# Where the turned context of the last stage comes from: 4 instead of 6 of 12 row tiles fetched back from DRAM, 8 turned by TensorE

## The chip, the core and the metric

The kernel runs on one core of one Trainium2 chip. The metric is the device time of one execution in microseconds. Three executions of the kernel before took 1492.9, 1490.07 and 1489.76 us; the median is 1490.07 us.

## The reference, cut to what matters

The whole computation is a small network on `x` (32 batches, 56 rows, width 256) with a context `ctx` (32 x 1500 x 256): linear attention with 16 heads over the context, a mixture of 8 experts, and then the part that the change touches:

```
h = layernorm(x)                                        # 32 x 56 x 256
scores = einsum('bsd,bmd->bsm', h, ctx) / sqrt(256)     # 32 x 56 x 1500
scores = where(mask, scores, -1e30)
attn = softmax(scores)
x = x + where(any(mask), einsum('bsm,bmd->bsd', attn, ctx), 0)
x = x + bitlinear_ffn(layernorm(x))                     # silu(q(x) w1) * (q(x) w2), quantised, then w3
```

`bitlinear_ffn` rounds each row to 8-bit integers by the row's largest magnitude, and the weights to -1, 0 or 1. The scores need the context with its 256 features on the partitions (turned); the readout `attn @ ctx` needs it as it stands in memory.

## The kernel before

Every stage is written engine by engine, with semaphores and a hand-written order. The first stage (linear attention) turns every context row with VectorE and, as a by-product, stores a part of the turned rows in DRAM (`ctxT`). The second stage is the experts. The third, `attention_and_network`, is the last, and it alone is changed.

**The last stage.** It works on pairs of batches: 16 pairs `p`, two batches `h` of a pair in the two halves of 128 partitions. A batch's 1500 context rows are 12 tiles (`SC`) of 125 rows. Before the scores of a pair can be made, all 12 tiles of both batches must be there turned:

- The first `NG` tiles of each batch are turned by TensorE. One *group* is two tiles of one batch: 4 transposes into a bank of PSUM (`transpose_group`, L1709), then a copy into `ctxT[h]` by ScalarE (`copy_group`, L1915) or VectorE (L2009). Even groups belong to batch 0 of the pair, odd ones to batch 1. With `NG` = 6 there are 6 groups, 0 to 5. Groups with the same parity use the same PSUM bank, so a group's transposes wait for the copy of the group two before (`t_copied`).
- The last `NF` = 6 tiles come back from `ctxT` in DRAM by two DMAs a pair (`fetch_turned`, L1601), one for each batch, into `cT_back`. For pair 0 they are not fetched: the prologue turns them too (`transpose_head`, `copy_head`).

The scores are three parts of 4 tiles, 500 columns each (`attention_scores`, L1741, matmuls at L1778). Part 1 reads 2 tiles from `ctxT` and 2 from `cT_back`, part 2 only `cT_back`.

**The order in one pair** (`body`, one for each engine; two pairs make one turn of the hardware loop). While pair `p` is attended, the context of pair `p + 1` is turned, and the network of pair `p - 1` runs.

- TensorE: score parts 1 and 2 of `p`; group 0; first half of the network's up product (`network_up`, L1812); groups 1 and 2; the transposes of the probabilities (L1786); group 3; readout parts 0 and 1 (L1802); group 4; `network_up` second half; readout 2 and 3; group 5; the transpose of the next normalised rows (`norm_transpose`, L1738), which also waits for the gated hidden values (`h_read`); readout 4 and 5; the transposes of the rounded hidden values (`network_turn`, L1828), which wait for `hq`; score part 0 of `p + 1`; `network_down` (L1835).
- VectorE: masks the score parts and takes the maximum (L2039); copies group 1; copies probabilities (L2052); copies group 3; the gated values of half 0 (L2091, L2093); copies probabilities again (L2052); adds the experts' results (`add_experts`, L2016, L2019); the norm; gated values of half 1; the rounding of the hidden values up to `hq` (L2104 to L2110); then `add_readout` (L2062) and the next rounding.
- ScalarE: copies groups 0, 2, 4 and 5, the exponentials (L1938), tanh (L1945), and small copies.
- SyncE issues all of the stage's plain DMAs: after the scores of `p` the fetch for `p + 1`, after readout parts 1, 3 and 5 the three parts of the context of `p + 2`, the mask, and the store of the result.
- GpSimd gathers the experts' rows, expands the mask and makes the reciprocal roots.

Of the kernel before, what the change touches and what calls it, by code (L numbers as in the profile page):

```python
# [16 lines left out]
P = 128  # L17
DC = D // P
# [10 lines left out]
Q = 32  # L29
NR = P // Q  # L30
UJ = 3
UC = 2 * UJ
# [1451 lines left out]
ROUND = 1.5 * 2.0 ** 23  # L1484
Q_MAX, Q_MIN = 127.0, -128.0
CLIP = 1e-5
NF = UC
NG = SC - NF
MASKED = 1e30
ROOT_GUESS = float(0x5F3759DF)  # L1490
# [2 lines left out]
def attention_and_network(nc, mem, dram, out):  # L1493


    with ExitStack() as ctx:
# [20 lines left out]
        ctxT = [sb(f"ctxT{h}", [P, DC, SC - NF, SP_]) for h in range(2)]  # L1517
# [78 lines left out]
        @block.sync  # L1596
        def _(sp):
            def load(p, q, m):
                load_part(sp, ctx_in[q], dram["ctx_2048"][bass.ds(p * 2, 2)], m, ctx_loaded[q][m])

            def fetch_turned(p):  # L1601
                for h in range(2):
                    sp.dma_start(cT_back[h][:, :, :, :, :].rearrange("p k m c s -> p k (m c s)"),
                                 dram["ctxT"][p * 4 + 2 * h + 1].rearrange("(k p) m s -> p k (m s)", p=P)).then_inc(cT_back_loaded, 16)

            def load_mask(p, q):
                for h in range(2):
                    sp.dma_start(mask[q][h * HALF:(h + 1) * HALF, :],
                                 dram["mask_BxS2_bk0"][bass.ds(p * 2 + h, 1)].to_broadcast([HALF, S])).then_inc(mask_loaded[q], 16)

            def store(p, q):
                for h in range(2):
                    sp.dma_start(out[p * 2 + h], xs[h * HALF:h * HALF + L, p, :]).then_inc(stored[q], 16)

            def body(p, q, first, last, i=0):
                if not (isinstance(p, int) and p == NP - 1):
                    sp.wait_ge(s_done, p * 3 + 3)
                    fetch_turned(p + 1)
                if not last:
                    for m in range(PARTS):  # L1620
                        sp.wait_ge(part_read, p * PARTS + m + 1)
                        load(p + 2, q, m)
                    load_mask(p + 2, q)
                if not first:
                    sp.wait_ge(x4_ready, p)
                    store(p - 1, 1 - q)

            load_mask(0, 0)
            for m in range(PARTS):
                load(1, 1, m)  # L1630
            load_mask(1, 1)
            body(0, 0, True, False)
            with sp.Fori(0, NP // 2 - 2) as i:
                body(i * 2 + 1, 1, False, False)
                body(i * 2 + 2, 0, False, False)
            body(NP - 3, 1, False, False)
            for p in (NP - 2, NP - 1):
                body(p, p % 2, False, True)
            sp.wait_ge(x4_ready, NP)
            store(NP - 1, 1)  # L1640
            for q in range(2):
                sp.wait_ge(stored[q], NP // 2 * 32)
# [65 lines left out]
        def _(pe):  # L1708
# [13 lines left out]

            def transpose_head(n):
                h, c0 = head(n)
                if n in (0, 2):
                    pe.wait_ge(ctx_loaded[0][1 + n // 2], 32)
                if n >= 2:
                    pe.wait_ge(head_copied[n % 2], n // 2)
                for c in range(2):
                    for k in range(DC):  # L1730
                        last = nc.tensor.transpose(t_view(n)[:, c, k, :], ctx_in[0][:, h, c0 + c, k * P:(k + 1) * P],
                                                   mem["ident"][0:SP_, 0:SP_])
                last.then_inc(head_done[n % 2], 1)
# [7 lines left out]
            def attention_scores(p, parts):  # L1741
                if 0 in parts:
                    pe.wait_ge(xnT_copied, p + 1)
                    for m in range(2):
                        pe.wait_ge(t_copied[m], p * NGB + 2)
                if 1 in parts:
                    for m in range(2):
                        pe.wait_ge(t_copied[m], p * NGB + NGB)
                    if isinstance(p, int) and p == 0:
                        for m in range(2):  # L1750
                            pe.wait_ge(head_copied[m], NF // 2)
                    else:
                        pe.wait_ge(cT_back_loaded, p * 32)
                WHOLE = (NR - 1) * Q
                for n in parts:
                    c0, c1 = 4 * n, 4 * n + 4
                    mid = min(max(SC - NF, c0), c1)
                    scores_at = ps_s[:, n, 0:500].rearrange("p (c s) -> p c s", c=4)
                    pieces = []
                    if mid > c0:  # L1760
                        pieces.append((slice(0, mid - c0), slice(0, SP_)))
                    if c1 > mid:
                        pieces += [(slice(mid - c0, 4), slice(0, WHOLE)), (slice(mid - c0, 4), slice(WHOLE, SP_))]
                    for cs, cols in pieces:
                        for k in range(DC):
                            for h in range(2):
                                rows = slice(h * HALF, (h + 1) * HALF)
                                back_at = slice(c0 + cs.start - SC + NF, c0 + cs.stop - SC + NF)
                                if c0 + cs.stop <= SC - NF:
                                    keys = ctxT[h][:, k, c0 + cs.start:c0 + cs.stop, :]  # L1770
                                elif cols.start == 0:
                                    keys = cT_back[h][:, k, 0:NR - 1, back_at, :].rearrange("p m c s -> p c m s")
                                else:
                                    keys = cT_back[h][:, k, NR - 1, back_at, 0:Q - PAD]
                                to = scores_at[rows, cs, cols]
                                if cols.stop == WHOLE:
                                    to = to.rearrange("p c (m s) -> p c m s", s=Q)
                                last = nc.tensor.matmul(to, xnT[:, k, rows], keys, start=k == 0, stop=k == DC - 1)  # L1778
                    last.then_inc(s_done, 1)
# [77 lines left out]
            def body(p, q, first, last, i=0):  # L1857
                def ahead(*groups):
                    if not last:
                        for g in groups:  # L1860
                            transpose_group(p + 1, 1 - q, g, i + q)

                attention_scores(p, (1, 2))
                if not first:
                    network_in(p - 1)
                ahead(0)
                if not first:
                    network_up(p - 1, 0)
                ahead(1, 2)
                probs_transpose(p)  # L1870
                ahead(3)
                readout(p, q, 0)
                readout(p, q, 1)
                ahead(4)
                if not first:
                    network_up(p - 1, 1)
                readout(p, q, 2)
                readout(p, q, 3)
                ahead(5)
                if not last:  # L1880
                    if not first:
                        pe.wait_ge(h_read, p * 2)
                    norm_transpose(p + 1)
                readout(p, q, 4, i)
                readout(p, q, 5)
                if not first:
                    network_turn(p - 1)
                if not last:
                    attention_scores(p + 1, (0,))
                if first:  # L1890
                    for n in range(3 * DC):
                        turn_weights(n)
                    pe.wait_ge(w_copied, 3 * DC)
                if not first:
                    pe.wait_ge(x3_ready, p + 1)
                    network_down(p - 1)
# [17 lines left out]
        def _(act):  # L1914
# [51 lines left out]
            def body(p, q, first, last, i=0):  # L1966
                def ahead(*groups):
                    if not last:
                        for g in groups:
                            copy_group(p + 1, g)  # L1970
# [9 lines left out]
                ahead(4)  # L1980
                if not first:
                    tanh(p - 1, 1)
                ahead(5)
                if not last:
                    copy_normT(p + 1)
                if first:
                    for n in range(3 * DC):
                        copy_weights(n)
# [16 lines left out]
        def _(dve):  # L2005
# [137 lines left out]
            def body(p, q, first, last, i=0):  # L2143
# [13 lines left out]
                if first:  # L2157
                    round_weights(0)
                copy_probsT(p, 2)
                if not last:  # L2160
                    add_experts(p + 1, 1 - q, i + q)
                    norm(p + 1, 1 - q)
# [91 lines left out]
```

## Time and profile before

| what | value |
|---|---|
| median of three executions | 1490.07 us |
| profiled execution, its own time | 1488.18 us |
| its span in the profile | 1486.4 us |
| TensorE busy over the span | 1328.1 us (89%) |
| VectorE busy over the span | 1139.1 us (77%) |
| ScalarE busy over the span | 925.6 us (62%) |
| bytes moved | 306.63 MB, mean 206 GB/s |
| the last stage's first TensorE work starts at | 1109.59 us of the span |

Times are counted from the start of the span. A timeline merges neighbouring instructions of one line: start, length, engine, line, what is written and read, shape, count, and in brackets the idle time before with what ended it. Float32 matmuls other than transposes leave two records each, so a readout part of 4 matmuls shows as 8 records. The granted clock (PEclk) is a share of 2.4 GHz: 1.00 is the upper level, 0.50 the lower one of 1.2 GHz.

### The profile page before, as it was taken

The page shows a single profiled execution, that of the slowest core. Times are in us where ns is not written, and L with a number is a line of the kernel's source. Part 1 is how long each engine was busy: PE and PEld are TensorE (multiplying, and loading weights), DVE is VectorE, ACT ScalarE, POOL GpSimd, SP SyncE. Part 2 cuts the span into 40 slices and gives each one's busy share as a digit, 9 for nine tenths or more (in the row PEclk, how much of TensorE's full clock was granted, in tenths as well). Part 3 has the DMA queues.
Part 4 walks back from the last instruction along what each step waited for, and adds up shares of the span by engine and source line. Part 5 has one row for each costly group of instructions (what it writes and reads, how often), then busy time and mean ns, then how long its engine had stood idle before and what let it go on. Part 6 is the DMA issues. An engine that isn't in the chain of part 4 may idle for free. (4 is left out here: it accounts for less than half of the span.)

```text
span 1486.4 us, 32673 instructions
## 1 busy us (share of the span) xinstructions
PE 1328.1 (89%) x10643; PEld 1167.2 (79%) x10643; DVE 1139.1 (77%) x2715; ACT 925.6 (62%) x1854; POOL 684.9 (46%) x945
## 2 busy tenths in 40 slices
PE   7899999999999999999536999999987899999994
PEld 7899999999999999999425999999974555555552
DVE  5888888888888888898586677677746577777774
ACT  6788888888888888888414666666633333333331
POOL 3355555555555555556245544444423343343321
PEclk9999999999999999999756999999999899999997
DMA  8678777777777777777027677876648699999960
GB/s 179 171 203 233 213 222 212 209 218 207 228 210 222 213 201 226 211 229 207 14 95 268 235 260 240 264 229 218 208 109 212 180 255 255 255 253 266 237 178 9
DMA packets 173468, 306.63 MB, mean 206 GB/s; under 512 B 13444, under 2 KB 122460, under 8 KB 173401
## 3 DMA queue, kind: packets, MB, share of 16 engines
q1 hardware_dynamic: 165369, 292.42, 67.8%
q0 software_dynamic: 3216, 8.79, 3.1%
q10 hardware_dynamic: 4816, 4.59, 0.9%
q8 instruction: 35, 0.57, 0.2%
q14 instruction: 32, 0.26, 0.1%
HBM read 250.04 MB, written 55.71 MB: 206 GB/s over the span
## 5 line engine op out<-in xcount | busy, mean ns | idle before, releaser
L273 POOL TENSOR_TENSOR ctx_lo<-ctx_first,ctx_hi 125x512 fp32r<-125x512 f32 x192 | 254.5, 1326 | 153.1 <-ACT ctx_hi L513 153.1
L55 PE MATMUL ps_k<-wk_hi,cT_hi 128*128 128x256 f32 x768 | 229.4, 299 | 15.3 <-DVE cT_lo L605 11.4
L629 DVE TENSOR_TENSOR fk_lo<-fk,fk_hi 125x512 fp32r<-125x512 f32 x192 | 177.3, 924 | 57.9 <-ACT fk_hi L521 56.0
L57 PE MATMUL ps_k<-wk_hi,cT_lo 128*128 128x256 f32 x768 | 215.3, 280 | 0.0
L56 PE MATMUL ps_k<-wk_lo,cT_hi 128*128 128x256 f32 x768 | 215.2, 280 | 0.0
L281 POOL TENSOR_TENSOR cT_lo<-cT_in,cT_hi 128x512 fp32r<-128x512 f32 x90 | 120.2, 1336 | 180.2 <-ACT cT_hi L496 180.2
L521 ACT ACTIVATE fk_hi<-fk 125x512 fp32r<-125x512 f32 x192 | 120.6, 628 | 79.1 <-DVE fk L623 78.4
L55 PEld LDWEIGHTS ps_k<-wk_hi,cT_hi 128*128 128x128 f32 x768 | 146.0, 190 | 29.4 <-issue 23.9
L614 DVE STREAM_TRANSPOSE squares<-ctx_first 128x256 f32<-128x256 f32 x360 | 137.0, 416 | 12.8 <-DMA ctxT<-squares 11.1
L57 PEld LDWEIGHTS ps_k<-wk_hi,cT_lo 128*128 128x128 f32 x768 | 146.1, 190 | 0.0
L56 PEld LDWEIGHTS ps_k<-wk_lo,cT_hi 128*128 128x128 f32 x768 | 145.9, 190 | 0.0
L623 DVE SCALAR_TENSOR_TENSOR fk<-ps_k,ek 125x512 f32<-125x512 f32 x192 | 125.8, 655 | 5.8 <-ACT ek L504 5.8
L55 PE MATMUL ps_g<-ctx_hi,fk_hi 125*128 125x258 f32 x408 | 117.5, 288 | 11.3 <-DVE fk_lo L629 11.3
L504 ACT ACTIVATE ek<-ek 125x512 f32<-125x512 f32 x192 | 121.5, 633 | 6.1
L513 ACT ACTIVATE ctx_hi<-ctx_first 125x512 fp32r<-125x512 f32 x192 | 119.2, 621 | 2.4 <-PE ps_t L336 2.4
L496 ACT ACTIVATE cT_hi<-cT_in 128x512 fp32r<-128x512 f32 x180 | 112.1, 623 | 13.3 <-DMA cT_in<-ctxT 13.1
L1445 DVE TENSOR_TENSOR hT_lo<-ex_h,hT_hi 128x256 fp32r<-128x256 f32 x154 | 67.7, 440 | 62.2 <-ACT hT_hi L1403 62.0
L56 PE MATMUL ps_g<-ctx_lo,fk_hi 125*128 125x258 f32 x408 | 115.2, 282 | 0.0
L57 PE MATMUL ps_g<-ctx_hi,fk_lo 125*128 125x258 f32 x408 | 115.1, 282 | 0.0
L502 ACT ACTIVATE ek<-ps_k 125x512 f32<-125x512 f32 x192 | 111.8, 583 | 4.0 <-PE ps_k L57 4.0
L1398 ACT ACTIVATE ex_h<-ps_h,bias 128x256 f32<-128x256 f32 x154 | 73.0, 474 | 60.2 <-DVE hT_lo L1445 40.5
L55 PE MATMUL ps_t<-ctx_hi,fk_hi 125*128 125x258 f32 x360 | 104.8, 291 | 0.0
(356 smaller groups left out, 3967.8 us busy)
## 6 DMA issues: line engine op xcount, KB each, us to landing
ctxT<-squares SPq DMA_DIRECT2D x240, 192.0 KB, 3.1
cT_in<-ctxT SPq DMA_DIRECT2D x60, 768.0 KB, 4.7
ctx_first<-in_ctx SPq DMA_DIRECT2D x63, 672.0 KB
cT_back<-ctxT SPq DMA_DIRECT2D x30, 768.0 KB, 5.9
shared<-in_ctx SPq DMA_DIRECT2D x24, 896.0 KB
c_ctx<-in_ctx SPq DMA_DIRECT2D x24, 896.0 KB
wi<-in_L_ffn_Wi SPq DMA_DIRECT2D x14, 1408.0 KB, 8.3
wo<-in_L_ffn_Wo SPq DMA_DIRECT2D x14, 1408.0 KB, 11.8
```

The costliest lines, as they stand in the source:

```text
L55: nc.tensor.matmul(out, lhs[0], rhs[0], start=start, stop=False)
L56: nc.tensor.matmul(out, lhs[0], rhs[1], start=False, stop=False)
L57: return nc.tensor.matmul(out, lhs[1], rhs[0], start=False, stop=stop)
L273: nc.gpsimd.tensor_tensor(mem["ctx_lo"][:, j % 3, :, 0:D], rows(j), mem["ctx_hi"][:, j % 3, :, 0:D], ALU.subtract).then_inc(clo_done, 1)
L281: nc.gpsimd.tensor_tensor(squared(cT_lo, j), turned_rows(j), squared(cT_hi, j), ALU.subtract).then_inc(lo_done[0], 1)
L496: nc.scalar.activation(squared(cT_hi, j), turned_rows(j), ACT.Copy).then_inc(hi_done, 1)
L504: nc.scalar.activation(ek[:, j % 2], ek[:, j % 2], ACT.Exp, scale=-1.0).then_inc(e_done, 1)
L513: nc.scalar.activation(mem["ctx_hi"][:, j % 3, :, 0:D], rows(j), ACT.Copy).then_inc(chi_done, 1)
L521: nc.scalar.activation(fk_hi[:, j % 2], fk[:, j % 2], ACT.Copy).then_inc(fhi_done, 1)
L614: last = nc.vector.transpose(squares[u % 2][:, :, c + i, :], ctx_in[u][:, c + i, :].rearrange("p (n s) -> p n s", s=Q))
L623: nc.vector.scalar_tensor_tensor(fk[:, j % 2], k_view(j), 0.0, ek[:, j % 2], ALU.max, ALU.add)\
L629: nc.vector.tensor_tensor(fk_lo[:, j % 2], fk[:, j % 2], fk_hi[:, j % 2], ALU.subtract).then_inc(flo_done, 1)
```

## The change

`NF` becomes 4 and `NG` 8: tiles 0 to 7 of every batch are turned by TensorE (8 groups a pair), tiles 8 to 11 come back from DRAM. The fetch is now four DMAs a pair, one for each batch and half of the features, each taking from every stored row the last 4 of its 6 tiles, in pieces of 512 bytes. VectorE copies group 5, ScalarE groups 6 and 7. In the prologue 4 groups are turned as heads and 8 as groups (6 and 6 before).

```diff
-NF = UC
+NF = 4
 NG = SC - NF
...
             def fetch_turned(p):
                 for h in range(2):
-                    sp.dma_start(cT_back[h][:, :, :, :, :].rearrange("p k m c s -> p k (m c s)"),
-                                 dram["ctxT"][p * 4 + 2 * h + 1].rearrange("(k p) m s -> p k (m s)", p=P)).then_inc(cT_back_loaded, 16)
+                    for k in range(DC):
+                        sp.dma_start(cT_back[h][:, k, :, :, :].rearrange("p m c s -> p m (c s)"),
+                                     dram["ctxT"][p * 4 + 2 * h + 1][k * P:(k + 1) * P, :, (UC - NF) * Q:UC * Q]).then_inc(cT_back_loaded, 16)
...
             def transpose_head(n):
                 h, c0 = head(n)
-                if n in (0, 2):
-                    pe.wait_ge(ctx_loaded[0][1 + n // 2], 32)
+                if n == 0:
+                    pe.wait_ge(ctx_loaded[0][2], 32)
...
-                        pe.wait_ge(cT_back_loaded, p * 32)
+                        pe.wait_ge(cT_back_loaded, p * 64)
...
                 readout(p, q, 2)
+                ahead(5)
                 readout(p, q, 3)
-                ahead(5)
+                ahead(6)
                 if not last:
                     if not first:
                         pe.wait_ge(h_read, p * 2)
                     norm_transpose(p + 1)
+                ahead(7)
                 readout(p, q, 4, i)
...
                     tanh(p - 1, 1)
-                ahead(5)
+                ahead(6)
                 if not last:
                     copy_normT(p + 1)
+                ahead(7)
...
                 copy_probsT(p, 2)
+                ahead(5)
                 if not last:
                     add_experts(p + 1, 1 - q, i + q)
                     norm(p + 1, 1 - q)
```

The three pieces at the end are TensorE's, ScalarE's and VectorE's `body`. `ahead(g)` is the transposes of group `g` on TensorE, and its copy on the other two.

TensorE, the loop's odd pair, from the second half of the up product to the transposes of the hidden values, before (`c_ps_r` is the readout, `c_ps_t` a group, `c_hb` on L1738 the normalised rows):

```order
L1820 MATMUL c_hb<-w2T,xqT 128x352 x2
L1802 MATMUL c_ps_r<-c_ctx,probsT 64x256 x8
L1719 MATMUL c_ps_t<-ident,shared 128x125 x4
L1736 REGISTER_ALU
L1738 MATMUL c_hb<-ident,c_xn 128x128 x2
L1792 ISA
L1796 REGISTER_ALU
L1802 MATMUL c_ps_r<-c_ctx,probsT 64x256 x8
L1828 MATMUL c_hb<-ident_b,hq 128x128 x5
```

The same place after the change:

```order
L1821 MATMUL c_hb<-w2T,xqT 128x352 x2
L1803 MATMUL c_ps_r<-c_ctx,probsT 64x256 x4
L1720 MATMUL c_ps_t<-ident,shared 128x125 x4
L1803 MATMUL c_ps_r<-c_ctx,probsT 64x256 x4
L1717 REGISTER_ALU
L1720 MATMUL c_ps_t<-ident,shared 128x125 x4
L1737 REGISTER_ALU
L1739 MATMUL c_hb<-ident,c_xn 128x128 x2
L1720 MATMUL c_ps_t<-ident,shared 128x125 x4
L1793 ISA
L1797 REGISTER_ALU
L1803 MATMUL c_ps_r<-c_ctx,probsT 64x256 x8
```

Group 5 now stands between readout 2 and 3, group 6 where 5 stood, and group 7 behind the transpose of the normalised rows.

VectorE, the same pair, from the gated values of half 0 to the experts' results, before (`probsT` is the copy of the probabilities):

```order
L2093 SCALAR_TENSOR_TENSOR hid<-hid,c,c_hb 128x352
L2052 COPY probsT<-c_ps_s 125x512
L2015 ISA
L2016 ISA
L2016 SCALAR_TENSOR_TENSOR x_0<-back,weight,xs 128x256
```

After the change:

```order
L2097 SCALAR_TENSOR_TENSOR hid<-hid,c,c_hb 128x352
L2056 COPY probsT<-c_ps_s 125x512
L2015 REGISTER_ALU
L2016 COPY ctxT<-c_ps_t 128x2x250
L2019 ISA
L2020 ISA
L2020 SCALAR_TENSOR_TENSOR x_0<-back,weight,xs 128x256
```

The copy of group 5 (L2016 after the change) stands ahead of the experts' results and of all that follows them on VectorE.

TensorE, score parts 1 and 2 at the head of the same pair, before:

```order
L1778 MATMUL c_ps_s<-ctxT,c_xnT 64x250 x4
L1778 MATMUL c_ps_s<-cT_back,c_xnT 64x2x96 x4
L1778 MATMUL c_ps_s<-cT_back,c_xnT 64x2x29 x4
L1778 MATMUL c_ps_s<-cT_back,c_xnT 64x4x96 x4
L1778 MATMUL c_ps_s<-cT_back,c_xnT 64x4x29 x4
```

After:

```order
L1754 REGISTER_ALU
L1779 MATMUL c_ps_s<-ctxT,c_xnT 64x500 x4
L1779 MATMUL c_ps_s<-cT_back,c_xnT 64x4x96 x4
L1779 MATMUL c_ps_s<-cT_back,c_xnT 64x4x29 x4
L1811 MATMUL c_hb<-ident_b,xq 128x128 x2
```

Part 1's twelve matmuls in three shapes became four of 500 columns.

## Rows read from the trace of the kernel before

**Rows 1.** Busy time by stretch: start:end, length, the five engines, clock, DMA share, GB/s
```profile
1260.00:1280.00 20.00, 18.23 (x155) 11.42 (x151) 15.12 (x48) 6.90 (x13) 8.06 (x20) 1.00 0.92 250
```
**Rows 2.** Timeline of TensorE, one pair in the middle of the stage
```profile
1262.15 1.06 PE L1778 MATMUL c_ps_s<-ctxT,c_xnT 128*64 128x250 f32 x8
...
1265.72 0.28 PE L1810 MATMUL c_hb<-ident_b,xq 128*128 128x128 bf16 x2
...
1268.86 1.57 PE L1786 MATMUL c_ps_s<-ident,probs 128*125 128x128 f32 x12 [0.75 <-ACT probs L1938]
1270.27 0.59 PE L1719 MATMUL c_ps_t<-ident,c_ctx 125*128 125x125 f32 x4
1270.79 1.95 PE L1802 MATMUL c_ps_r<-shared,probsT 125*64 125x256 f32 x16
1272.67 0.65 PE L1719 MATMUL c_ps_t<-ident,c_ctx 125*128 125x125 f32 x4
...
1273.84 1.95 PE L1802 MATMUL c_ps_r<-shared,probsT 125*64 125x256 f32 x16
1275.72 0.65 PE L1719 MATMUL c_ps_t<-ident,c_ctx 125*128 125x125 f32 x4
1276.56 0.43 PE L1738 MATMUL c_hb<-ident,c_xn 128*128 128x128 f32 x2 [0.19 <-DVE hid L2093]
...
1279.66 0.62 PE L1828 MATMUL c_hb<-ident_b,hq 128*128 128x128 bf16 x6 [0.79 <-DVE hq L2110]
...
1282.76 1.06 PE L1778 MATMUL c_ps_s<-ctxT,c_xnT 128*64 128x250 f32 x8
```
**Rows 3.** Timeline of VectorE in the same pair
```profile
1270.90 0.68 DVE L2012 COPY ctxT<-c_ps_t 128x500 f32<-128x500 f32 x1 [0.61 <-PE c_ps_t L1719]
1271.49 0.51 DVE L2091 SCALAR_TENSOR_TENSOR hid<-th,c_hb 128x352 f32<-128x352 f32 x1
...
1272.54 0.68 DVE L2052 COPY probsT<-c_ps_s 125x512 f32<-125x512 f32 x1
1273.14 0.47 DVE L2016 SCALAR_TENSOR_TENSOR x<-back,weight,xs 128x256 f32<-128x256 f32 x1
...
1279.08 0.53 DVE L2110 TENSOR_SCALAR hq<-hid 128x704 bf16<-128x704 f32 x1
```
**Rows 4.** Waits of SyncE's queue, 1180 to 1440 us: total, times, longest
```profile
SPq L49 <- PE c_ps_r L1802: 116.3, 36, 5.9
```
**Rows 5.** The tile `cT_back`, 1180 to 1440 us: its DMAs' time from issue to landing
```profile
DMA to landing us min/median/max: 4.2/6.1/9.8
```
**Rows 6.** Timeline of TensorE, start of the last stage: transposes of context alone
```profile
1109.59 4.74 PE L1731 MATMUL c_ps_t<-ident,shared 125*128 125x125 f32 x20 [6.49 <-PEq L1168]
```
**Rows 7.** TensorE by stretch of 1 us, there: length, busy (count), clock, DMA share, GB/s
```profile
1112.00:1113.00 1.00, 1.00 (x7) 0.50 0.76 137
...
1114.00:1115.00 1.00, 0.81 (x8) 1.00 1.03 274
```
**Rows 8.** Idle stretches of TensorE elsewhere, from its timelines
```profile
40.96 0.39 PE L55 MATMUL ps_g<-ctx_hi,fk_hi 125*128 125x258 f32 x1 [3.17 <-DVE fk_lo L629]
...
1120.98 0.59 PE L1903 MATMUL c_hb<-w_sums,ones 128*128 128x3 f32 x2 [1.55 <-DVE w_sums L2120]
...
1135.40 1.57 PE L1786 MATMUL c_ps_s<-ident,probs 128*125 128x128 f32 x12 [2.40 <-ACT probs L1938]
```
**Rows 9.** TensorE by stretch of 1 us, behind or in those idle stretches
```profile
42.00:43.00 1.00, 1.00 (x7) 0.54 0.05 12
...
45.00:46.00 1.00, 1.00 (x8) 0.76 0.00 0
...
1121.00:1122.00 1.00, 0.57 (x2) 0.50 1.02 287
...
1134.00:1135.00 1.00, 0.00 (x0) 1.00 1.02 412
```
**Rows 10.** Timeline of VectorE in the prologue of the last stage
```profile
1116.00 4.93 DVE L2120 TENSOR_REDUCE w_sums<-w_in 128x1 f32<-128x1536 f32 x3
```

## The prediction

> **What bounds the last stage now.** I read the busy times by stretch first, then the timelines of TensorE and VectorE for one pair, then the waits. The stretches show how full the engines are: in 20 us TensorE is busy 18.23, VectorE 15.12, ScalarE 6.90, the DMA engines 0.92 of the time at 250 GB/s, and the granted clock is 1.00, the upper level of 2.4 GHz [rows 1]. None of these is at its limit, so the bound must be a chain. The timeline of TensorE gives its period: score part 1 starts at 1262.15 and again at 1282.76, 20.61 us a pair [rows 2]. TensorE is idle only at three places in it: 0.75 us ahead of the transposes of the probabilities (it waits for ScalarE's exponentials), 0.19 us ahead of the normalised rows, and 0.79 us ahead of `network_turn`, where it waits for VectorE's `hq` [rows 2]. So the chain is: score parts 1 and 2 on TensorE, softmax on VectorE and ScalarE, the transposes of the probabilities, then VectorE's long run (copy of group 3 at 1270.90, gated values, probabilities, experts' results at 1273.14, `hq` from 1279.08 [rows 3]), then TensorE again. In its last third, the readouts and groups on TensorE run beside VectorE's run, with 0.98 us to spare (0.19 and 0.79). VectorE's run has nothing to spare: from 1270.90 its rows follow one another with no wait.
>
> **VectorE: one more copy, and a wait for what it copies.** The copy of group 5 now stands behind the second copy of the probabilities and ahead of the experts' results. The copy itself: the next instruction starts 0.59 us after the copy of group 3 (1270.90 to 1271.49 [rows 3]); I take 0.60. The wait: VectorE reaches the new copy at 1273.14, where the experts' results start now [rows 3]. TensorE makes group 5 behind readout 2. Everything on TensorE ahead of that is unchanged: readout parts 2 and 3 start at 1273.84 and take 1.88 us together (to group 5's 1275.72), so readout 2 ends at 1274.78 and group 5 starts there [rows 2]. From the start of a group on TensorE to the start of its copy on VectorE are 0.63 us (1270.27 [rows 2] to 1270.90 [rows 3]), so the copy starts at 1275.41. VectorE waits 2.27 us. Wait and copy are 2.87 us, and the experts' results start at 1276.01.
>
> This wait stands in VectorE's queue ahead of the norm, the gated values of half 1 and `hq`, all of which the chain passes. TensorE's `norm_transpose` waits for the gated values, `network_turn` for `hq`: both come 2.87 us later, `network_turn` at 1282.53 in place of 1279.66. All behind it (score parts, softmax, exponentials, the next transposes of the probabilities) moves with it, and the next group 5 is made a fixed time behind those. So the period grows by the whole 2.87 us.
>
> **TensorE: two more groups.** One group takes 0.48 to 0.52 us (1270.27 to 1270.79, 1275.72 back to the 0.65 us of its row [rows 2]). With group 6 the work ahead of `norm_transpose` ends at 1276.85; that now waits for the gated values until 1279.43, 2.87 us behind its 1276.56. TensorE is then idle for 2.58 us in one piece. Behind it come 2.31 us of normalised rows and readouts (1276.56 to 1279.66 less 0.79 us idle [rows 2]) and 0.52 us of group 7, done at 1282.26, 0.2 us ahead of `hq`. Both groups cost nothing beside VectorE's longer run; without it they would cost 1.04 less the 0.98 us to spare.
>
> **TensorE: score part 1.** Its matmuls stream 250, 192 and 58 columns in three shapes before and 500 in one after. Parts 1 and 2 now take 3.57 us for 1000 columns (1262.15 to 1265.72 [rows 2]), 1.79 for 500. The new part has the same columns: nothing, bounded by 0.1 us a pair either way.
>
> **ScalarE** copies 4 to 5 groups, 0.6 us of an engine busy 6.90 of 20 us [rows 1]; it waits at each copy for TensorE. Nothing, and its late copy of group 7 is needed only by the next part 1, over 4 us later.
>
> **SyncE and the transfers.** Four fetches are issued for two. SyncE's queue waited 116.3 us in 36 pieces for readouts [rows 4], over 3 us each, ahead of the context loads queued behind the fetch, which covers two more issues. Fetches now land 6.1 us after issue in the middle and 9.8 at most [rows 5]. The new ones move 1.05 MB a pair, not 1.57, but in pieces of 512 bytes, not 3 KB. They are issued behind score part 2 and needed at the next score part 1, some 20 us later. Nothing; the bound above is among the rivals.
>
> **Prologue and the ends.** VectorE copies two heads, not three. Its sum over the weights, which starts the chain there, began at 1116.00 behind the third [rows 10]; 20 transposes, five heads, take 4.74 us at mostly the lower clock [rows 6], so two heads, of which VectorE copies one, are 1.9 us there and half of it at the upper: I take 1.6 us sooner, -1.6, bounded by -4 and +3, since the clock moves in this stretch. In pair 0 VectorE is late through the rounding of the weights and reaches the copy after group 5 is made: +0.6. Pair 15 has no next pair and turns nothing: unchanged. The other 14 pairs have the full pattern: 14 x 2.87 = 40.2 us.
>
> **The clock.** The 2.58 us idle per pair are new. Three earlier idle stretches tell what they may do. After 3.17 us idle (to 40.96 [rows 8]) the clock fell to the lower level, 1.2 GHz, just after 42.0 and was back at 2.4 GHz before 46.0 [rows 9], about 3.4 us. At 1120.98 two short idle stretches were enough: 1.55 us [rows 8], and the clock stood at 0.50 in 1121 to 1122 [rows 9]. But the 2.40 us before 1135.40 [rows 8] cost nothing: the clock was 1.00 in their midst [rows 9]. So 2.58 us fall sometimes; with two of three near rows falling, I take two of three pairs. A stretch of 3.4 us at the lower level loses 1.7 us of TensorE's work, and begins beside or behind the idle stretch, where only 0.2 us are covered by `hq`. I take 1.4 us for each fall (bounds 0 and 1.5): 9 or 10 falls are 13 us. The Trainium skill ("TensorE: Matmul & The Clock Gate", Part 4: PE-mode transpose) says that the upper clock does not engage for transposes, which do not count as work of TensorE. By that rule group 6, `norm_transpose` and group 7 would lengthen the quiet stretch and every pair would fall, 14 x 1.4 = 20 us. The trace disagrees: with nothing but such transposes from 1109.59 [rows 6] the clock rose from 0.50 to 1.00 by 1114 [rows 7]. I keep two of three.
>
> **The sum.** 40.2 + 0.6 - 1.6 + 13 = 52 us on the profiled execution's own 1488.2 us: 1540.4. That execution lies 1.9 us below the median of 1490.07, so for the median I say **1542 us**.
>
> **Rivals.**
> - *The clock holds.* The idle stretch is nearly that of 1135.40, which cost nothing. Then the sum has no 13 us: 1529. For it: the row nearest in length. Against it: 14 tries, and the two rows that fell. The same page ("Why this matters for your kernels") warns only of idle stretches longer than this one, and so stands with this rival. Chance 0.30.
> - *Only the copy costs.* If group 5 were made before VectorE asks for it, the pair would pay 0.6 us: 14 x 0.6, some 1497. Against it: readout 2 cannot start before 1273.84, which is later than 1273.14. Chance 0.04.
> - *Not slower: the transfers set the pace.* DMA engines are at 0.92 [rows 1]. If the context loads, not the chain, set 20.61 us a pair, then 0.52 MB less at 250 GB/s returns 2.1 us a pair, 14 x 2.1 = 29 us: 1461. It decides from the point where a load lands after TensorE asks for it and VectorE's wait fits in that lateness. Against it: SyncE waits for readouts, not the other way [rows 4]. Chance 0.03.
> - *The small pieces come late.* If the four fetches landed one after another at 6.1 us each, 24.4 us, they would overrun the some 20 us to the next score part by over 4: 14 x 4.5 more than the 1529, near 1592. Chance 0.05.
>
> **How the numbers follow.** Forecast with falls 0.58, clock holds 0.30, copy only 0.04, not slower 0.03, late pieces 0.05. The likeliest case with no fall in half the pairs or one in all reaches from 1536 to 1552 and the bounds of the prologue and of score part 1 widen it; the range must take in the second case, 1529, and its prologue bound: 1524 to 1556. Less than 0.2% (3 us) can't be told from no change: faster 0.03, the same 0.02, slower 0.95.
>
> **What would show it.** Right: VectorE idle some 2.3 us ahead of the copy of group 5, ended by `c_ps_t`; TensorE idle some 2.6 us ahead of the transposes of `c_xn`; a period of 23.5 us at clock 1.00, near 24.9 where it falls; the granted clock of the last stage below 1.00 in several slices. Wrong: a period under 22 us, an idle stretch ended by `cT_back`, or a TensorE that isn't idle at the normalised rows.

## The result, and the profile after

The kernel after takes 1547.12 us (median of 4 executions, 1545.94 to 1548.48) against 1490.62 us before (1489.76 to 1492.9): a ratio of 1.0371, 95% interval 1.0356 to 1.0386. The change costs 56.5 us. The profiled execution took 1545.94 us; its span is 1544.2 us, against 1486.4.

First the busy times by stretch, for two stretches of 20 us (columns as in [rows 1]):

```profile
1240.00:1260.00 20.00, 17.13 (x127) 9.27 (x127) 15.03 (x47) 4.71 (x10) 6.30 (x20) 1.00 0.77 190
1260.00:1280.00 20.00, 16.86 (x109) 9.99 (x107) 12.69 (x35) 6.55 (x12) 4.20 (x6) 0.83 0.73 184
```

The DMA engines went from 0.92 to about 0.75, and every compute engine does less per stretch (VectorE, in the first of the two, hardly: 15.03 us for 15.12). TensorE's granted clock, 1.00 in [rows 1], is 1.00 in one stretch and 0.83 in the next.

Next the timeline of TensorE in a pair, to compare with [rows 2]:

```profile
1287.52 1.57 PE L1787 MATMUL c_ps_s<-ident,probs 128*125 128x128 f32 x12 [0.75 <-ACT probs L1941]
1288.93 0.59 PE L1720 MATMUL c_ps_t<-ident,c_ctx 125*128 125x125 f32 x4
...
1292.51 1.08 PE L1803 MATMUL c_ps_r<-shared,probsT 125*64 125x256 f32 x8
1293.52 0.65 PE L1720 MATMUL c_ps_t<-ident,c_ctx 125*128 125x125 f32 x4
1294.10 1.08 PE L1803 MATMUL c_ps_r<-shared,probsT 125*64 125x256 f32 x8
1295.11 0.65 PE L1720 MATMUL c_ps_t<-ident,c_ctx 125*128 125x125 f32 x4
1298.22 0.43 PE L1739 MATMUL c_hb<-ident,c_xn 128*128 128x128 f32 x2 [2.47 <-DVE hid L2097]
1298.49 0.67 PE L1720 MATMUL c_ps_t<-ident,c_ctx 125*128 125x125 f32 x4
1299.09 3.50 PE L1803 MATMUL c_ps_r<-shared,probsT 125*64 125x256 f32 x16
1302.53 0.63 PE L1829 MATMUL c_hb<-ident_b,hq 128*128 128x128 bf16 x6
```

And VectorE in the same pair, to compare with [rows 3]:

```profile
1291.20 0.68 DVE L2056 COPY probsT<-c_ps_s 125x512 f32<-125x512 f32 x1
1294.20 0.68 DVE L2016 COPY ctxT<-c_ps_t 128x500 f32<-128x500 f32 x1 [2.32 <-PE c_ps_t L1720]
1294.80 0.48 DVE L2020 SCALAR_TENSOR_TENSOR x<-back,weight,xs 128x256 f32<-128x256 f32 x1
...
1302.73 0.48 DVE L2066 SCALAR_TENSOR_TENSOR x<-c_ps_r,c_rec,x 128x256 f32<-128x256 f32 x1 [1.19 <-PE c_ps_r L1803]
```

Group 5 is made at 1293.52, VectorE waits 2.32 us for it, and copies it in 0.60 us. TensorE, done with group 6 at 1295.76 (1295.11 + 0.65), then idles 2.47 us until VectorE's gated values come. The two readout parts behind that, as long as the 1.95 us of two parts in [rows 2] at the upper clock, take 3.50 us here. The granted clock by stretches of 1 us there tells why (columns as in [rows 7]):

```profile
1296.00:1297.00 1.00, 0.00 (x0) 1.00 1.15 217
1297.00:1298.00 1.00, 0.00 (x0) 1.00 0.90 176
1298.00:1299.00 1.00, 0.78 (x6) 0.94 1.03 303
1299.00:1300.00 1.00, 1.00 (x5) 0.50 1.02 279
1300.00:1301.00 1.00, 1.00 (x8) 0.50 1.11 262
1301.00:1302.00 1.00, 1.00 (x8) 0.50 1.00 139
1302.00:1303.00 1.00, 1.00 (x12) 0.85 0.27 66
```

The clock falls to the lower level, 1.2 GHz, just behind the idle stretch, and is back some 3.4 us later. This is called a fall from here on. VectorE now waits 1.19 us for the readouts and `network_turn` starts at once, without its wait for `hq`: in such a pair TensorE ends the chain.

The pairs can be read off one row each, the transposes of the probabilities; from one such row to the next is a period. Three of them, and the last:

```profile
1238.05 1.57 PE L1787 MATMUL c_ps_s<-ident,probs 128*125 128x128 f32 x12 [0.75 <-ACT probs L1941]
1261.54 1.57 PE L1787 MATMUL c_ps_s<-ident,probs 128*125 128x128 f32 x12 [0.68 <-ACT probs L1941]
...
1287.52 1.57 PE L1787 MATMUL c_ps_s<-ident,probs 128*125 128x128 f32 x12 [0.75 <-ACT probs L1941]
...
1510.17 2.64 PE L1787 MATMUL c_ps_s<-ident,probs 128*125 128x128 f32 x12 [1.60 <-ACT probs L1941]
```

From the second such row (1166.49) to the last are 14 periods, 343.7 us, where before they were 288.2 (1165.88 to 1454.05). Five periods are 23.49 to 23.55 us, like 1238.05 to 1261.54. Six are 24.5 to 24.8 and three 26.0 to 26.1, like 1261.54 to 1287.52. The excess over 23.5 us is 14.7 us in all.

Where the 57.8 us of the two spans come from: the stages ahead ended 2.5 us earlier (1107.10 against 1109.59, the same instructions); from there to the first steady pair +3.1; 14 pairs +55.5; the end +1.7, where the last pair's transposes of the probabilities run at the lower clock, 2.64 us.

### The profile page after: what moved, and what is told of

It reads as the page before. It is cut to its first block and busy times, and to the rows that moved or that the text cites. A ratio compares the mean times of both kernels' runs of the same rounds, so it can differ in the third digit from the quotient of the medians.

```text
span 1544.2 us, 32558 instructions
## 1 busy us (share of the span) xinstructions
PE 1363.2 (88%) x10507; PEld 1174.0 (76%) x10507; DVE 1145.3 (74%) x2726; ACT 934.6 (61%) x1867; POOL 686.6 (44%) x945
## 5 line engine op out<-in xcount | busy, mean ns | idle before, releaser
L629 DVE TENSOR_TENSOR fk_lo<-fk,fk_hi 125x512 fp32r<-125x512 f32 x192 | 179.7, 936 | 58.8 <-ACT fk_hi L521 56.5
L55 PEld LDWEIGHTS ps_k<-wk_hi,cT_hi 128*128 128x128 f32 x768 | 145.2, 189 | 28.9 <-issue 23.5
L1921 ACT ACTIVATE ctxT<-c_ps_t 128x500 f32<-128x500 f32 x83 | 48.3, 585 | 95.4 <-PE c_ps_t L1720 94.2
```

Of the source, the lines that this page charges most:

```text
L55: nc.tensor.matmul(out, lhs[0], rhs[0], start=start, stop=False)
L629: nc.vector.tensor_tensor(fk_lo[:, j % 2], fk[:, j % 2], fk_hi[:, j % 2], ALU.subtract).then_inc(flo_done, 1)
```

## The experiments

Each ran on the same chip as runs of the kernel before, whose median there was 1490.3 to 1492.6 us. "The 14 pairs" are those from the second row of the transposes of the probabilities to the last.

**1. The copy behind the norm.** Against the change, VectorE's list alone:

```diff
                 copy_probsT(p, 2)
-                ahead(5)
                 if not last:
                     add_experts(p + 1, 1 - q, i + q)
                     norm(p + 1, 1 - q)
+                ahead(5)
```

> VectorE's copy of group 5 moves behind the experts' results and the norm; all else as in the change. Theory (the copy's place makes VectorE wait 2.3 us for readout 2 and group 5, and the idle TensorE behind it lets the clock fall): VectorE reaches the copy about when group 5 is made, so a pair pays 0.7 us, not 2.9, TensorE idles under 1 us and the clock holds: about 1504 us. Rival (two more groups on TensorE, or the 512-byte pieces, cost the time): no change, about 1547.

Measured 1503.13 us (1501.85 to 1504.82), ratio to before 1.0073 (1.0048 to 1.0099). TensorE's rows of a pair:

```profile
1191.35 1.57 PE L1787 MATMUL c_ps_s<-ident,probs 128*125 128x128 f32 x12 [0.75 <-ACT probs L1941]
1199.89 0.43 PE L1739 MATMUL c_hb<-ident,c_xn 128*128 128x128 f32 x2 [0.30 <-DVE hid L2097]
1202.99 0.63 PE L1829 MATMUL c_hb<-ident_b,hq 128*128 128x128 bf16 x6 [0.36 <-DVE hq L2114]
1212.67 1.57 PE L1787 MATMUL c_ps_s<-ident,probs 128*125 128x128 f32 x12 [0.68 <-ACT probs L1941]
```

The period is 21.36 us (21.32 and 21.40 in turn), the idle stretch ahead of the normalised rows 0.30 us, and the clock holds through the 14 pairs. 44 of the 56.5 us hang on the place of one copy in one queue.

**2. The copy on ScalarE.** Against the change, VectorE's `ahead(5)` is gone and ScalarE has it:

```diff
                     tanh(p - 1, 1)
+                ahead(5)
                 ahead(6)
```

> ScalarE copies group 5, VectorE has its list of before; TensorE and the fetch as in the change. Theory: VectorE's run is as before, TensorE's two groups (1.04 us) meet 0.98 us to spare, so 0 to 0.2 us a pair, plus 3 us of the prologue: 1490 to 1497. Rival (TensorE's own added work sets the period): 14 x 1 us more, 1505 or above. Rival (the pieces): 1547.

Measured 1489.8 us (1487.95 to 1496.06), ratio 0.9994 (0.9976 to 1.0012). Periods are 20.48 to 20.56 us, and TensorE has no wait left at the normalised rows or at `hq`:

```profile
1282.00 0.65 PE L1720 MATMUL c_ps_t<-ident,c_ctx 125*128 125x125 f32 x4
1282.48 0.38 PE L1739 MATMUL c_hb<-ident,c_xn 128*128 128x128 f32 x2
1282.70 0.59 PE L1720 MATMUL c_ps_t<-ident,c_ctx 125*128 125x125 f32 x4
```

So eight groups and the smaller fetch cost nothing by themselves: the two groups fit in what TensorE had to spare.

**3. Work in the idle stretch.** The change, with transposes whose result is not used:

```diff
+            def keep_busy(p, n):
+                pe.wait_ge(t_copied[1], p * NGB + 3)
+                for _ in range(n):
+                    nc.tensor.transpose(ps_t[1][:, 0:P], mem["ident"][:, :], mem["ident"][:, :])
...
+                        keep_busy(p + 1, 18)
                         pe.wait_ge(h_read, p * 2)
                     norm_transpose(p + 1)
```

> The change, with 18 transposes of the identity (some 2.3 us) added on TensorE behind group 6, where it idles; their result is not used. Theory (14.8 us of the loss are the clock's): every period is 23.5 us, about 1531 us, and the granted clock is 1.00 through the loop. Rival (the longer periods have another cause, such as late transfers): 1547 or more.

Measured 1533.62 us (1532.48 to 1537.3), ratio 1.0284 (1.0247 to 1.0321). The idle stretch is 0.50 us, the granted clock is 1.00 and the periods are 23.49 to 23.57 us in all 14 pairs:

```profile
1322.80 0.43 PE L1739 MATMUL c_hb<-ident,c_xn 128*128 128x128 f32 x2 [0.50 <-DVE hid L2103]
```

Adding 2.3 us of useless work to each pair makes the kernel 13.5 us faster: that is the clock's part.

**4. The place alone.** The kernel before, with group 5 moved on both engines, 6 tiles still fetched whole:

```diff
                 readout(p, q, 2)
+                ahead(5)
                 readout(p, q, 3)
-                ahead(5)
...
                 copy_probsT(p, 2)
+                ahead(5)
```

(ScalarE's `ahead(5)` is gone; the second piece is VectorE's.)

> The kernel before (6 tiles fetched whole, 6 groups), with only group 5 moved: made between readout 2 and 3, and copied by VectorE ahead of the experts' results. Theory: the wait alone brings the loss: period 23.5 us, and TensorE idles over 3 us a pair, so the clock falls in nearly all: 1535 to 1552. Rival (more groups or small pieces cost the time): about 1490.

Measured 1549.64 us (1543.66 to 1550.67), ratio 1.039 (1.0354 to 1.0426). VectorE waits 2.32 us for group 5, as in the change. TensorE idles longer, the clock falls in every pair, and none is as short as 23.5 us; all 14 take 24.2 to 25.7:

```profile
1200.04 0.43 PE L1738 MATMUL c_hb<-ident,c_xn 128*128 128x128 f32 x2 [3.05 <-DVE hid L2092]
```

Without any further group and without small pieces the whole loss is there.

**5. The fetch in small pieces.** The kernel before, the fetch split:

```diff
+                    for k in range(DC):
+                        for c0, c1 in ((0, 2), (2, 6)):
+                            sp.dma_start(cT_back[h][:, k, :, c0:c1, :].rearrange("p m c s -> p m (c s)"),
+                                         dram["ctxT"][p * 4 + 2 * h + 1][k * P:(k + 1) * P, :, c0 * Q:c1 * Q]).then_inc(cT_back_loaded, 16)
```

> The kernel before, with its two fetches a pair split into eight, in pieces of 256 and 512 bytes (all 6 tiles still come back). Theory (the fetch has slack of nearly a period, whatever its pieces): 1490, within 3 us. Rival (small pieces or SyncE's longer issue delay the context loads or the scores): 1495 or above, with TensorE waiting for a transfer.

(TensorE's wait for the fetches counts eight a pair there, not two.) Measured 1502.43 us (1498.98 to 1505.12), ratio 1.0077 (1.0058 to 1.0097): the rival, in size. But no row of TensorE waits for a transfer. The stretches of 20 us show a DMA share of 1.00 to 1.09, and VectorE's addition of the experts' results, 0.47 us before (0.55 once), takes a median of 0.90 us over the 14 pairs. VectorE's row of one pair:

```profile
1255.76 1.71 DVE L2018 SCALAR_TENSOR_TENSOR x<-back,weight,xs 128x256 f32<-128x256 f32 x1
```

And GpSimd's row at that moment, which ends when the stretched one does:

```profile
1254.90 2.29 POOL L1663 TENSOR_SCALAR mask_bias<-c_mask 128x1500 f32<-128x1500 uint8 x1 [5.92 <-DMA c_mask<-in_mask_BxS_bk]
```

(1254.90 + 2.29 = 1257.19; 1255.76 + 1.71 = 1257.47.) The mask lands late, GpSimd expands it late, and the expansion falls on VectorE's addition. Over the 14 pairs the additions are 8.0 us longer than before, and the 14 periods together 7.9 us (296.1 against 288.2), so this is what the pairs lose. The mask is late for two reasons: it lands 11.1 us after its issue in the middle, 9.0 before, and it is issued about 1 us later, behind a fetch that holds SyncE's queue for 6.7 to 8.4 us, where it took 1.02 for the two DMAs before:

```profile
1270.45 7.98 SPq L1605 DMA_DIRECT2D cT_back<-ctxT  x8
```

**6. Group 3 on ScalarE.** The kernel before; ScalarE copies groups 0, 2, 3, 4 and 5, VectorE only group 1. ScalarE's list:

```diff
                 copy_probsT(p)
+                ahead(3)
                 ahead(4)
```

> The kernel before, with ScalarE copying group 3 too, so that VectorE copies only group 1. Theory (VectorE's run sets the period until TensorE's 0.98 us to spare are used up): 19.6 to 19.7 us a pair, 1476 to 1480. Rival (the DMA engines, at 0.92, are the next bound): 1485 to 1490, with TensorE or VectorE waiting for a context load.

Measured 1482.76 us (1481.31 to 1485.8), ratio 0.9946 (0.9928 to 0.9965). It is 7.5 us faster than the kernel before, where 10 to 14 were expected. Neither side was quite right: nine periods are 19.8 to 20.0 us, five 20.7 to 21.3. In the long ones GpSimd's expansion meets VectorE's addition (in one of the five the second addition, L2020, of 2.43 us), with no wait for a context load. VectorE's:

```profile
1271.26 2.10 DVE L2017 SCALAR_TENSOR_TENSOR x<-back,weight,xs 128x256 f32<-128x256 f32 x1
```

GpSimd's:

```profile
1270.81 2.27 POOL L1661 TENSOR_SCALAR mask_bias<-c_mask 128x1500 f32<-128x1500 uint8 x1 [5.13 <-DMA c_mask<-in_mask_BxS_bk]
```

**7. Eight groups, VectorE copies one.** The change with both moves of 2 and 6.

> The change (8 groups, 4 tiles fetched), with ScalarE copying groups 3 and 5 besides its own, so that VectorE copies only group 1. Theory (TensorE has nothing to spare with 8 groups, so a shorter run of VectorE gains nothing): 20.5 us a pair, about 1489. It stands 12 to 14 us above the same with 6 groups: the price of two groups where TensorE sets the period. Rival (VectorE still sets it): 1480 or below.

Measured 1489.4 us (1486.26 to 1496.1), ratio 0.9995 (0.998 to 1.001); periods 20.37 to 20.46 us. VectorE's shorter run gains nothing here, since TensorE has no pause left but the 0.75 us at the exponentials. The two groups cost 6.6 us between runs 6 and 7, not the 12 to 14 expected. Of the profiled executions' difference 2.3 us are in the 14 pairs (285.9 against 283.6 us). Without the meeting with GpSimd, at 19.85 us a pair, run 6 would take 277.9 us for them, an estimate, and the groups would cost 8 us there; that is still less than expected.

**8. Less work in the idle stretch.** Run 3 with 8 transposes, not 18.

> The change with 8 added transposes behind group 6, not 18: some 1.0 us of work, so that TensorE idles some 1.5 us a pair. Theory (a single idle stretch of this length is too short to lower the clock in most pairs): 1531 to 1538. Rival (the clock falls as soon as it idles at all for so long): 1543 or above.

Measured 1533.76 us (1533.53 to 1539.0), ratio 1.0287 (1.0264 to 1.0309). At the normalised rows TensorE idles 1.59 us in one piece, and the periods are 23.48 to 23.56 us, no fall in 14 pairs:

```profile
1277.63 1.04 PE L1785 MATMUL c_ps_t<-ident 128*128 128x128 f32 x8
1280.25 0.43 PE L1739 MATMUL c_hb<-ident,c_xn 128*128 128x128 f32 x2 [1.59 <-DVE hid L2103]
```

**9 and 10. The mask earlier.** To part the two in run 5 and to collect what run 6 left, SyncE loads the mask ahead of the context parts. Run 9 is run 6 with this edit (ScalarE copies one group more than before, group 3), run 10 is run 5 with it:

```diff
+                    sp.wait_ge(bias_ready, p + 1)
+                    load_mask(p + 2, q)
                     for m in range(PARTS):
                         sp.wait_ge(part_read, p * PARTS + m + 1)
                         load(p + 2, q, m)
-                    load_mask(p + 2, q)
```

> Three groups on ScalarE more than before's kernel has (6 groups, VectorE copies only group 1), and SyncE loads the next mask ahead of the context parts, once GpSimd has expanded this pair's. Theory (in the run without this, VectorE's addition of the experts' results was stretched from 0.47 to up to 2.4 us because GpSimd expanded the late mask at the same time): GpSimd starts at about 3 us earlier, the addition takes 0.47 us in every pair, the period is 19.6 us, 1474 to 1479. Rival (the DMA engines hold the period at what they need): as without it, about 1483.

> The kernel before with the fetch in eight small pieces, and the mask loaded ahead of the context parts. Theory (the small pieces cost 12 us only because they made the mask late and GpSimd's expansion fell on VectorE's addition): back to 1488 to 1493. Rival (the transfers themselves are the bound at a DMA share of 1.07): still 1500 or above, with waits for loads in TensorE's or VectorE's rows.

Run 10 took 1513.37 us (1509.99 to 1516.14), ratio 1.0145 (1.0125 to 1.0165), worse than run 5. The addition is back to 0.47 us in every pair, but now TensorE waits for the transfers themselves, mostly for the context loads:

```profile
1290.08 1.06 PE L1781 MATMUL c_ps_s<-ctxT,c_xnT 128*64 128x250 f32 x8 [0.63 <-DMA cT_back<-ctxT]
...
1295.72 0.64 PE L1722 MATMUL c_ps_t<-ident,shared 125*128 125x125 f32 x4 [1.78 <-DMA shared<-in_ctx]
```

And SyncE's queue takes up to 12 us over the eight fetches of a pair:

```profile
1271.34 12.03 SPq L1605 DMA_DIRECT2D cT_back<-ctxT  x8
```

So my theory of run 5 fell as the whole cause: the stretched addition was real, but with the mask earlier the kernel is slower still. What holds the loads back is open between two: the full DMA engines, or SyncE's queue, which from 1180 to 1440 us still waited for readouts 36 times (116.3 us in all) before, 23 times (41.6 us) in run 5 and only twice (2.3 us) in run 10. Nor does run 10 price the small pieces alone, since the earlier mask, with whole fetches, brings waits for loads in run 9 too.

Run 9 spread widely: of six executions three took 1476.62 to 1487.43 us and three 1504.64 to 1508.49, with a median of 1496.04 against 1492.63 before. The ratio of 0.9925 (0.9896 to 0.9954) is that of the three short ones alone, and no gain of the kernel as it ran. The profiled execution (1504.64 us) shows both: four periods of 19.78 to 19.86 us, as the theory had it, then eight of 22.6 to 23.6, with TensorE waiting for `cT_back` and for context loads, then 21.03 and 19.85. The DMA share is 1.03 among the short ones and 1.02 among the long ones. With 19.82 us in all 14 pairs it would have taken 1477.5 us, an estimate; the shortest execution took 1476.62. Why the later periods are longer than the transfers of one pair need is open. I would not ship it.

## Where the prediction was right, and where it missed

The forecast was 1542 us, within 1524 to 1556; 1547.12 was measured. The cause and the chain were right: VectorE's wait, TensorE's idle stretch and the fallen clock are all in the trace. Two sizes were off, the cost of a fall and the prologue.

- **The wait and the copy** (2.87 us a pair, 40.2 in all): measured 2.9 (23.5 less 20.6), with the wait at 2.32 for 2.27 and the copy at 0.60. Runs 1 and 2 take it away, run 1 by the copy's place in VectorE's queue, run 2 by giving it to ScalarE; run 4 brings it by the place alone.
- **Two more groups cost nothing** on TensorE: run 2, 20.52 us a pair. Nor did score part 1's new shape: parts 1 and 2 take 3.51 us (1280.87 to 1284.38), 3.57 before.
- **The clock** (13 us, by 9 or 10 falls at 1.4 us): 14.7 us by 9 falls of 14, and run 3 gives 13.5 back. The number of falls was right, the term was mis-sized in what a fall costs, 1.6 us on average and not 1.4: six cost 1.0 to 1.3 us, three 2.5 to 2.6, above the bound of 1.5. In those three the clock stays low for two spells on end, as from 1271.8 to 1278.2:

```profile
1271.00:1272.00 1.00, 0.00 (x0) 0.79 0.86 233
1272.00:1273.00 1.00, 0.76 (x4) 0.50 1.02 291
...
1278.00:1279.00 1.00, 1.00 (x6) 0.80 0.66 90
```

  That the share came out is partly luck, as it rested on three rows, and two of them say less than was read from them. At 1120.98 [rows 8] the clock was already falling from 1120 to 1121 (0.84), within the stretch of 1.55 us, and not behind two short stretches. And the stretch of 2.40 us ahead of pair 0's transposes, which cost nothing before, had a fall in it in the kernel after, at the same length:

```profile
1131.00:1132.00 1.00, 0.00 (x0) 0.81 1.09 291
...
1132.65 2.92 PE L1787 MATMUL c_ps_s<-ident,probs 128*125 128x128 f32 x12 [2.40 <-ACT probs L1941]
```

  So the length of the idle stretch alone doesn't decide: 1.55 us fell before and 1.59 us never did in run 8, 2.40 us did and did not, 2.47 us did in 9 of 14. What else decides is open.
- **The range.** With the terms as given, 7 falls of 1.4 us and 14 of 1.5 make 1539 and 1550, not 1536 and 1552. Nothing hangs on it.
- **The rule on transposes** (in the Trainium skill, "TensorE: Matmul & The Clock Gate", Part 4: PE-mode transpose): by it run 8's eight transposes would not count and its pairs would fall as before; there is no fall in 14. The trace disagrees with the rule here as in [rows 7]. The advice of the same page of the Trainium skill against idle stretches of more than about 3 us ("Why this matters for your kernels") would have let this one pass. The trace disagrees: 2.47 us were enough in 9 of 14 pairs.
- **The prologue** (-1.6 us): this step missed. VectorE did start its sum 1.6 us sooner in the stage (4.78 us behind TensorE's first transposes, 6.41 before), but then waited for GpSimd's gather, which the three heads had hidden:

```profile
1111.88 4.93 DVE L2124 TENSOR_REDUCE w_sums<-w_in 128x1 f32<-128x1536 f32 x3
1118.14 0.49 DVE L2020 SCALAR_TENSOR_TENSOR x<-back,weight,xs 128x256 f32<-128x256 f32 x1 [1.33 <-DMA back<-rows_out,from_row]
```

  From the stage's first transposes to the first transposes of the probabilities 0.3 us were gained (25.55 against 25.81), and the pair behind lost 3.4, most of it at the lower clock (its readouts took 2.97 us, not 1.95). The -1.6 and +0.6 came out as +3.1. The end's +1.7 was not in the sum, nor the 2.5 us by which the stages ahead ended earlier with the same instructions.
- **The fetch costs nothing**: right for this kernel. Its DMAs land in 3.7 us each, 4.9 at most, and the DMA share from 1180 to 1440 us is 0.76. SyncE spends 2.86 us on the four fetches and still waits for readouts behind them, 133.5 us in 32 pieces. But the reason given, that it has a period's time, was too simple: in run 5, where small pieces move the same bytes as before, the kernel is 12 us slower.

## What to carry to other kernels

In a queue written by hand, ask of each new entry when its input is ready, not only how long it runs: a copy of 0.6 us, put 2.3 us ahead of its input on the engine that sets the period, cost 2.9 us a pair. Then ask what the other engines do in the new gap: TensorE's idle 2.5 us lowered its clock in 9 of 14 pairs and added a third to that loss. Give such a copy to the engine that has time to wait for it; here that was ScalarE (run 2).

## What was unexpected of the hardware

- An idle stretch of 2.47 us lowered TensorE's clock in 9 of 14 pairs, 3.05 us in all 14 (run 4), 1.59 us in none (run 8). Yet 1.55 us were enough once before.
- VectorE's addition of two SBUF tiles took up to 2.44 us, not 0.47, while GpSimd expanded the mask, and ended about 0.3 us behind it (runs 5 and 6). With the mask expanded earlier it took 0.47 us in every pair (runs 9 and 10). The Trainium skill ("GPSIMD Engine Reference", 8. Key points) says that GpSimd shares its SBUF interfaces with VectorE, to the harm of instructions with two SBUF inputs; the rows agree.
- The DMA engines show a share of 0.98 to 1.07 in the long periods of runs 9 and 10, at 216 to 248 GB/s, and 1.00 to 1.09 through run 5 at 238 to 253 GB/s. But run 6, at 19.8 us a pair, moves 263 GB/s at a share of 0.98. So the share alone doesn't tell what the DMA engines can still move, and the 0.92 of [rows 1] is no measure of the room that was left.
- SyncE's queue was held 6.7 to 8.4 us by eight fetches in small pieces in run 5 and up to 12 us in run 10, against 1.02 us by two whole ones.
